# Reordering the front of a fused gated cross-attention and mixture-of-experts kernel, and starting its down-projections two steps later

## The diff under test

The lists of all engines are reordered; the work of the expert steps stays the same. On TensorE, the scores of batch 1 go ahead of the transposes of batch 0's normalised tiles, the product of `x` with the gate (`x_gate`) goes from the front into the wait between the two halves of steps 0 and 1, there are more fillers, and batch 1's `attend` goes ahead of step 3's up-projection. GpSimd takes the high parts of weights 0 and 1 where it took 0, 5, 6 and 7, and splits the low parts of weights 0 to 13 ahead of the first `hid_lo` (before, 0 to 10). ScalarE takes the others. `hid` begins at step 7 where it began at 6, the down-projections at step 11 where they began at 9; from step 16 on both schedules are as before. `exp_columns` of batch 1 goes from ScalarE to VectorE, and `x2_low` of batch 1 goes ahead of the `hid` of step 13.

```diff
@@ -42,17 +42,17 @@
 LOW_BY_VECTOR = STEPS - 1
-HIGH_BY_POOL = (0, 5, 6, 7)
+HIGH_BY_POOL = (0, 1)
 HALF_COLS = [slice(0, TOK // 2), slice(TOK // 2, TOK)]
...
 
-    if s < 6:
+    if s < 7:
         return 0
-    if s <= 8:
-        return {6: 1, 7: 3, 8: 5}[s]
+    if s <= 11:
+        return {7: 1, 8: 3, 9: 5, 10: 6, 11: 8}[s]
     if s <= 16:
...
@@ -66,21 +66,21 @@
 
-    if s < 9:
+    if s < 11:
         return 0
-    return s - 8 if s < 16 else s - 7
+    return {11: 1, 12: 2, 13: 4, 14: 5, 15: 7}.get(s, s - 7)
 
...
     if s < 3:
-        return HIGH_BY_POOL[-1] + 1
+        return 8
     return min(2 * s + 4, HALVES)
...
 
-    late = {0: 6, 1: 7, 2: 8, 3: 9, 8: 20, 9: 22, 10: 23, 11: 24, 12: 25, 13: 26, 14: 28, 15: 30}
+    late = {0: 7, 1: 8, 2: 9, 3: 10, 4: 11, 8: 20, 9: 22, 10: 23, 11: 24, 12: 25, 13: 26, 14: 28, 15: 30}
     return late.get(g, 2 * g + 2)
...
@@ -176,14 +176,13 @@
         ps_k, ps_a, ps_c, ps_v = H1[0], H1[1], H2[0], H2[1]
-        ps_vc, ps_g = H2[1], Y[1][:, 0:E]
-        ps_xg = H2[0][:, 0:T * E]
-        ps_x = [PB[0], Y[1]]
+        ps_vc, ps_g = H2[1], H2[0][:, 0:E]
+        ps_x = [[PB[0], PB[0], Y[1], Y[1]], [Y[1]] * T]
         ps_sim = [[PB[1], Y[0], H1[0], H1[1]], [Y[1]] * T]
...
 
-        ps_og = Y[0][:, 0:T * E].rearrange("p (i n) -> p i n", n=E)
+        ps_og, ps_xg = (Y[0][:, k * T * E:(k + 1) * T * E].rearrange("p (i n) -> p i n", n=E) for k in range(2))
         ps_x2 = [[PB[1], PB[1], PB[0], PB[0]], [Y[1]] * T]
...
@@ -309,8 +307,9 @@
             power(0, 0, slice(0, T))
-            w_high(0)
-            w_low(0)
+            for h in range(2):
+                w_high(h)
+                w_low(h)
 
...
@@ -321,13 +320,11 @@
             pool.tensor_scalar(part_gap[:], part_gap[:], 0.25, None, ALU.mult).then_inc(s_var1, 1)
+            power(1, 2, HALF_TILES[0])
             pool.wait_ge(s_var1, 5)
...
             pool.tensor_tensor(out=rstd[:, 1], in0=var_eps[:, 1], in1=minus_half[:], op=ALU.pow).then_inc(s_rstd, 1)
-            power(1, 2, HALF_TILES[0])
-            pool.wait_ge(s_xn, T // 2)
-            w_low(1)
             power(2, 2, HALF_TILES[1])
...
@@ -339,18 +336,15 @@
             pool.tensor_tensor(out=gate_pair[:, 1], in0=gate_w, in1=gate_pair[:, 0], op=ALU.subtract).then_inc(s_gp, 1)
-            for h in range(3, 11):
-                if h in HIGH_BY_POOL:
-                    w_high(h)
-                if h == 10:
+            for h in range(3, 14):
+                if h == 12:
                     power(3, 3, slice(0, T))
                 w_low(h)
-            low_part(0)
-            w_low(11)
-            for h in range(12, HALVES):
-                low_part(h - 11)
+            for h in range(14, HALVES):
+                low_part(h - 14)
                 w_low(h)
-            low_part(5)
+            for s in range(2, 6):
+                low_part(s)
             for s in range(6, STEPS):
...
@@ -366,9 +360,9 @@
 
-            def x_columns(b):
-                act.wait_ge(s_xt, b + 1)
-                act.activation(x_col[:, b], ps_x[b][:], ACT.Copy).then_inc(s_xc, 1)
+            def x_columns(b, k, cols):
+                act.wait_ge(s_xt, k + 1)
+                act.activation(x_col[:, b, cols], ps_x[b][2 * k % T][:, cols], ACT.Copy).then_inc(s_xc, 1)
 
...
@@ -405,15 +399,18 @@
             act.activation(k_col[:], ps_k[:, 0:B * J], ACT.Identity, bias=par_a[:, C_BK:C_BK + 1]).then_inc(s_k, 1)
-            x_columns(0)
+            x_columns(0, 0, HALF_COLS[0])
+            act.wait_ge(s_par_b, 16)
+            act.activation(gates[:], par_b[:, C_GX:C_GX + 2], ACT.Tanh).then_inc(s_gates, 1)
             act.wait_ge(s_aps, 1)
...
             act.activation(c_all[:].rearrange("p b j -> p (b j)"), ps_c[:, 0:B * J], ACT.Copy, scale=SCALE).then_inc(s_c, 1)
-            act.wait_ge(s_par_b, 16)
+            x_columns(0, 1, HALF_COLS[1])
             act.wait_ge(s_vcps, 1)
             act.activation(v_col[:], ps_vc[:, 0:B * J], ACT.Identity, bias=par_b[:, C_BV:C_BV + 1]).then_inc(s_vc, 1)
-            act.activation(gates[:], par_b[:, C_GX:C_GX + 2], ACT.Tanh).then_inc(s_gates, 1)
+            act.wait_ge(s_gps, 1)
+            act.activation(gate_c, ps_g, ACT.Copy).then_inc(s_g, 1)
             exps(0, 0, 1)
...
@@ -421,17 +418,15 @@
             exp_columns(0, 2, 2, 2)
-            x_columns(1)
-            w_high(1)
-            act.wait_ge(s_xgps, 1)
-            act.activation(xg[:].rearrange("p i e -> p (i e)"), ps_xg, ACT.Copy).then_inc(s_xg, 1)
+            x_columns(1, 2, slice(0, TOK))
             w_high(2)
+            w_high(3)
             x2_high(0, 0, HALF_COLS[0])
-            w_high(3)
-            w_high(4)
+            for h in range(4, 8):
+                w_high(h)
+            x2_high(0, 1, HALF_COLS[1])
             exps(1, 0, T + 1)
             exps(1, 1, T + 1)
-            x2_high(0, 1, HALF_COLS[1])
             exps(1, 2, T + 2)
...
@@ -453,10 +448,8 @@
                         bring(g)
-                if s == 0:
+                if s == 1:
                     gap(0)
-                if s == 1:
-                    exp_columns(1, 3, 0, T)
                 if s < 9:
...
@@ -540,14 +533,18 @@
 
+            def exp_columns_1():
+                dve.wait_ge(s_et, 4)
+                dve.tensor_copy(e_col[:, 1], ps_e[1][0][0:J]).then_inc(s_ec1, 1)
+
             def scores_0():
                 dve.wait_ge(s_og, 1)
-                chain(dve.tensor_tensor(sc_part, ps_og, e_inv[:, 0].unsqueeze(2).broadcast_to([P, T, E]), ALU.mult))
-                dve.wait_ge(s_xg, 1)
-                dve.tensor_tensor(sc[:, 0], sc_part, xg[:], ALU.add).then_inc(s_sc0, 1)
+                dve.wait_ge(s_xgps, 1)
+                chain(dve.tensor_tensor(sc_part[:], ps_og, e_inv[:, 0].unsqueeze(2).broadcast_to([P, T, E]), ALU.mult))
+                dve.tensor_tensor(sc[:, 0], sc_part[:], ps_xg, ALU.add).then_inc(s_sc0, 1)
 
             def normalise_half(half):
-                dve.wait_ge(s_rstd, 3 + half)
+                dve.wait_ge(s_rstd, 2 + 2 * half)
                 for i in range(2 * half, 2 * half + 2):
...
@@ -578,6 +575,8 @@
                     note(dve.max_index(which[b][:, i], best[b][:, i], sc[:, b, i]))
+
+            def places_as_ones(b):
                 all_noted()
...
@@ -615,9 +614,6 @@
                 dve.bn_stats(stats[:, 1, i], x_in[:, 1, i]).then_inc(s_stats1, 1)
-            dve.wait_ge(s_gps, 1)
-            dve.tensor_copy(gate_c, ps_g).then_inc(s_g, 1)
-
             dve.wait_ge(s_c, 1)
...
@@ -626,14 +622,14 @@
             top_tiles(0, slice(1, 2), links[0])
+            dve.wait_ge(s_sim, 3)
+            sim_tile(0, 2)
+            dve.wait_ge(s_sim, 4)
+            sim_tile(0, 3)
             dve.wait_ge(s_gates, 1)
...
                               None, ALU.mult).then_inc(s_v, 1)
-            dve.wait_ge(s_sim, 3)
-            sim_tile(0, 2)
-            dve.wait_ge(s_sim, 4)
-            sim_tile(0, 3)
             top_tiles(0, slice(2, 3), links[0] - 1)
...
@@ -655,12 +651,13 @@
             x2_low(0, 0, HALF_COLS[0])
-            dve.wait_ge(s_rstd, 2)
+            dve.wait_ge(s_rstd, 3)
             dve.wait_ge(s_sim, 5)
...
             sim_tile(1, 1)
-            top_tiles(1, HALF_TILES[0], links[0])
+            first_sims = links[0]
             normalise_half(1)
+            top_tiles(1, HALF_TILES[0], first_sims)
             sim_tile(1, 2)
...
@@ -669,12 +666,15 @@
             best_two(0)
+            exp_columns_1()
             places(0)
...
                 if s == 0:
+                    places_as_ones(0)
+                if s == 1:
                     probabilities(0)
...
@@ -688,17 +688,18 @@
                     variances(B + 1, all_tiles)
+                if s == 13:
+                    x2_low(1, 2, slice(0, TOK))
                 for j in range(hid_done(s - 1) if s else 0, hid_done(s) if s < 28 else 0):
...
                                              op0=ALU.mult, op1=ALU.mult).then_inc(s_nmr, 1)
-                if s == 13:
-                    x2_low(1, 2, slice(0, TOK))
                 if s == 15:
...
                     places(1)
+                    places_as_ones(1)
                 if s == 16:
...
@@ -725,11 +726,8 @@
 
-            def x_transposes(b):
-                pe.wait_ge(s_x[b], 16)
-                for i in range(T):
-                    last = pe.transpose(tiles(ps_x[b])[:, i], x_in[:, b, i], ident)
-                last.then_inc(s_xt, 1)
+            def x_transpose(b, i):
+                return pe.transpose(tile_of(ps_x, b, i), x_in[:, b, i], ident)
 
...
@@ -747,7 +745,7 @@
             def x_gate(b, i):
-                return pe.matmul(ps_xg[:, i * E:(i + 1) * E], x_col[:, b, i * P:(i + 1) * P], gate_c, start=True, stop=True)
+                return pe.matmul(ps_xg[:, i], x_col[:, b, i * P:(i + 1) * P], gate_c, start=True, stop=True)
 
...
@@ -813,38 +811,42 @@
             pe.wait_ge(s_const, 3)
-            x_transposes(0)
```

(66 more changed lines are left out.)

## What the kernel has to compute

```python
def reference(x, ctx, g_x, g_f, Wq, bq, Wk, bk, Wv, bv, w12, w3, gate_w):
    q = layernorm(x) @ Wq + bq                      # x: 2 x 512 x 128, float32
    k, v = ctx @ Wk + bk, ctx @ Wv + bv             # ctx: 2 x 77 x 128
    attn = softmax(einsum('bid,bjd->bij', q, k) * 128 ** -0.5)
    x = x + tanh(g_x) * (attn @ v)
    n = layernorm(x)
    scores = einsum('btd,ed->bte', n, gate_w)       # 8 experts
    top, idx = top_k(scores, 2)
    probs = sum over the two of one_hot(idx) * softmax(top)
    h1, h2 = halves of einsum('btd,ehd->bteh', n, w12)        # 256 each
    out = einsum('bteh,edh->bted', silu(h1) * h2, w3)
    return x + tanh(g_f) * sum_e probs[..., e] * out[:, :, e]
```

## Baseline

| what | before |
|---|---|
| median of 3 runs | 93.16 us |
| the profiled execution, its own time | 93.59 us |
| its span in the trace | 91.8 us |
| PE busy | 86.8 us (95%) |
| DVE busy | 63.8 us (70%) |
| ACT busy | 63.4 us (69%) |
| POOL busy | 64.8 us (71%) |
| mean granted TensorE clock | 0.997 |

### Its profile

The page is one execution under the profiler, slowest core; times in us unless marked ns, Lnnn a source line. Parts: engine busy times, 40 slices in busy tenths (PEclk is TensorE's granted clock), DMA queues, the critical chain, the costliest instruction groups (busy, mean ns, idle before and its releaser), DMA issues.

```text
span 91.8 us, 1499 instructions
## 1 busy us (share of the span) xinstructions
PE 86.8 (95%) x429; PEld 70.1 (76%) x429; DVE 63.8 (70%) x180; ACT 63.4 (69%) x134; POOL 64.8 (71%) x75
## 2 busy tenths in 40 slices
PE   5999999799999999999899999999999999999960
PEld 4597999688776767687788888888888888888940
DVE  0378799889997997565666956569667998664040
ACT  2465477899799999887446743598996959742210
POOL 6058655999967899999992681089996698995000
PEclk9999999999999999999999999999999999999998
DMA  1968991000199400000000004990000030000012
GB/s 24 323 192 313 420 423 38 0 0 5 33 296 386 203 0 0 0 0 7 0 0 4 0 7 161 375 368 14 0 0 7 0 114 4 0 0 0 0 42 72
DMA packets 3416, 8.80 MB, mean 96 GB/s; under 512 B 720, under 2 KB 1360, under 8 KB 3280
## 3 DMA queue, kind: packets, MB, share of 16 engines
q1 hardware_dynamic: 3120, 8.49, 25.7%
q10 hardware_dynamic: 288, 0.22, 0.8%
HBM read 8.15 MB, written 0.56 MB: 95 GB/s over the span
## 4 chain that ended last, share of the span: by engine, by line
PE 62%; POOL 14%; DMA 9%; ACT 7%; DVE 2%; issue 2%; SPq 1%; DVEq 0%; ACTq 0%
POOL hid_lo L308 8%; PE H1a L768 7%; PE H2a L768 7%; PE H2b L768 7%; PE H1b L768 7%; POOL w_lo L302 5%; DMA par_a<-params_a 4%; PE Yb L797 4%; DMA spread_b<-scratch 4%; PE Yb L799 4%; PE Yb L801 4%; PE Ya L797 3%; PE Ya L799 3%; PE Ya L801 3%; DMA scratch<-prob_t 2%
## 5 line engine op out<-in xcount | busy, mean ns | idle before, releaser
L308 POOL TENSOR_TENSOR hid_lo<-hid,hid_hi 128x512 fp32r<-128x512 f32 x31 | 39.5, 1298 | 10.4 <-ACT hid_hi L449 10.3
L449 ACT ACTIVATE hid_hi<-hid 128x512 fp32r<-128x512 f32 x32 | 19.2, 622 | 1.4 <-DVE hid L605 1.4
L302 POOL TENSOR_TENSOR w_lo<-w_raw,w_hi 128x384 fp32r<-128x384 f32 x16 | 16.1, 1016 | 2.1 <-DVE x_n L552 1.0
L598 DVE TENSOR_TENSOR glu<-silu,H2a 128x512 f32<-128x512 f32 x16 | 10.9, 683 | 7.7 <-ACT silu L443 5.1
L598 DVE TENSOR_TENSOR glu<-silu,H2b 128x512 f32<-128x512 f32 x15 | 10.2, 682 | 4.0 <-ACT silu L443 3.3
L605 DVE TENSOR_TENSOR hid<-glu,PBa 128x512 f32<-128x512 f32 x16 | 10.9, 682 | 2.8 <-POOL hid_lo L308 1.8
L443 ACT ACTIVATE silu<-H1b 128x512 f32<-128x512 f32 x15 | 8.9, 592 | 5.3 <-PE H1b L768 5.1
L443 ACT ACTIVATE silu<-H1a 128x512 f32<-128x512 f32 x16 | 9.5, 591 | 3.3 <-PE H1a L768 3.2
L605 DVE TENSOR_TENSOR hid<-glu,PBb 128x512 f32<-128x512 f32 x16 | 10.6, 682 | 0.1
L768 PE MATMUL H1a<-x_hi,w_hi 128*128 128x512 f32 (+1 forms) x17 | 7.0, 411 | 0.5 <-ACT x_hi L384 0.5
L290 POOL TENSOR_TENSOR rstd<-var_eps,minus_half 128x4 f32<-128x4 f32 (+1 forms) x4 | 3.5, 871 | 5.3 <-DVE var_eps L515 5.2
(11 more groups left out here) (218 smaller groups left out, 209.5 us busy)
## 6 DMA issues: line engine op xcount, KB each, us to landing
spread_b<-scratch SPq DMA_DIRECT2D x5, 512.0 KB, 5.1
w_raw<-weights SPq DMA_DIRECT2D x3, 768.0 KB, 6.2
spread_b<-scratch SPq DMA_DIRECT2D x1, 1024.0 KB, 7.0
w_raw<-weights SPq DMA_DIRECT2D x2, 384.0 KB, 4.0
x_in<-x SPq DMA_DIRECT2D x2, 256.0 KB, 3.6
spread_b<-scratch SPq DMA_DIRECT2D x2, 256.0 KB, 3.6
out<-x_n SPq DMA_DIRECT2D x1, 256.0 KB, 2.0
out<-x_n SPq DMA_DIRECT2D x2, 128.0 KB, 1.7
```

What stands on the lines that cost most here:

```text
L302: pool.tensor_tensor(out=w_lo[:, h], in0=w_raw[:, h], in1=w_hi[:, h], op=ALU.subtract).then_inc(s_wlo, 1)
L308: pool.tensor_tensor(out=hid_lo[:, s % RING], in0=hid[:, s % SHORT], in1=hid_hi[:, s % RING], op=ALU.subtract).then_inc(s_hlo, 1)
L449: act.activation(hid_hi[:, s % RING], hid[:, s % SHORT], ACT.Copy).then_inc(s_hhi, 1)
L598: dve.tensor_tensor(glu[:, s % RING], silu[:, s % SHORT], H2[bank_of(s)][:], ALU.mult).then_inc(s_glu, 1)
```

## Forecast, written ahead of the run

TensorE was taken to bound the kernel (86.8 us busy of 91.8). A saving of 1.7 us, less 0.3 us of the front and perhaps 0.5 us of new stalls, gave 0.9 us: 92.3 us, range 91.5 to 93.1.

## Timing with the edit

The kernel now needs 0.72% more time.

The changed kernel took 93.82 us (median of 9 runs, 93.62 to 94.91) where the kernel before took 93.26 us (median of 9 runs, 93.06 to 94.00): a ratio of 1.0072, interval 1.0039 to 1.0105. It is slower by about 0.6 us, where 0.9 us less was forecast.

A forecast was written before the change was run, and what follows sets the result against it.

The forecast's parts named there:

- TensorE bounds the kernel, and only its gaps ahead of 45 us count: Whole kernel: TensorE busy 86.8 of 91.8 us; only its own gaps and added work before 45 us count.
- The front costs only 0.2 to 0.4 us, by TensorE's own work: Steps 0 and 1: gate products (0.9 us) fill a 0.47 us wait; the second half begins 0.2 to 0.4 us later.
- More fillers balance the gate products taken out, to within about 0.2 us: End of the front: six gate passes (0.67 us) leave, three fillers of 0.24 to 0.33 us come; balanced within 0.2 us.
- Taking exp columns off ScalarE is a relief: Before 40 us: with other relief, helps remove four down-projection stalls (0.9 us) and one or two others (0.3 us).
- Down-projections from step 11 and an earlier x_lo save 1.7 us, less half a microsecond of new stalls: Before 45 us: stalls of 0.9 and 0.3 us and the x_lo wait, about 0.5 us, go; perhaps 0.5 us new.
- The strongest way to be slower: Steps 9 and 10 lose two down-projections (1.4 us), probabilities leave late, up-projections wait for glu: 94.0 us; chance of slower 0.13.

The follow-up runs named there:

- the schedule alone: The kernel before with only hid from step 7, down-projections from step 11, GpSimd's order of w_lo and hid_lo, and batch 1's earlier x_lo changed: 93.05 us, ratio 0.9969.

## Afterwards

### Why the prediction was wrong

The forecast was a gain of 0.9 us; the change cost 0.6 us.

- **TensorE bounds the kernel, and only its gaps ahead of 45 us count.** This held: counted from x_hi of the second half (ScalarE's rounding of the second 256 tokens of batch 0, for which steps 0 and 1 wait), the gate scores of batch 1 (near 44 us) come 0.37 us later than before once the one down-projection of 0.70 us that is still to follow is added, and TensorE's last products 0.35 us later.
- **The front costs only 0.2 to 0.4 us, by TensorE's own work.** This is the step that failed, and the main cause of the slowdown. With only the front reordered (the order of TensorE and ScalarE up to step 1 and who splits the high weights), the kernel took 94.03 us, 1.0073 of before, some 0.7 us more; the rest of the change together took nothing away from that. The sum added TensorE's passes and fillers, and for them it was right: counted from the first normalised tile, the second half of steps 0 and 1 began 0.36 us later. It did not ask what each other engine now does between x_hi of the second half and the first glu, for which the up-projections of the next steps wait. Behind x_hi, step 7 comes 0.64 us later than before in the whole change, and 0.48 of that is there with the front alone. ScalarE runs four exponentials of batch 1 there where it ran two, so silu of step 0 comes 2.80 us behind x_hi instead of 2.33; with that order put back in the front alone, it took 93.42 us, 1.0011: a fall of some 0.6 us, of which the traces show 0.28. VectorE's list behind x_hi is longer too: it sits idle for 0.43 us ahead of the scores that need the gate products. ScalarE's 1.28 us table load stands in the same chain, so no slack was left there. The Trainium skill, page ScalarE: Activation LUTs, section What ACT_TABLE_LOAD costs, states about 1283 ns for the load and a drain of about 1380 ns besides. The trace agrees with the first (1.28 us) and not with the second: the load starts 0.02 us behind the last exponential, and the next activation 0.01 us behind the load's end (17.37 + 1.28, then 18.66).
- **More fillers balance the gate products taken out, to within about 0.2 us.** This held, at its edge: from the first normalised tile to x_hi of the second half it is 4.14 us after and 3.95 before. But the balance was not needed: two of the fillers stand ahead of the transposes that lead to x_hi, and without those two that stretch took 3.72 us and the whole change 93.68 us, 1.0038 of before instead of 1.0072.
- **Taking exp columns off ScalarE is a relief.** It did not count that VectorE takes over a copy of 0.69 us just ahead of glu of step 0, and put that at nothing. glu came 3.94 us behind x_hi instead of 3.41 with the front alone (2.94 before), and step 7 another 0.16 us later. With the copy back on ScalarE, and batch 1's attend behind step 3's up-projection again, the kernel took 93.68 us, 1.0042. In the whole change the exponentials' order alone gains nothing (94.07 us), since VectorE's list is then the longer of the two.
- **Down-projections from step 11 and an earlier x_lo save 1.7 us, less half a microsecond of new stalls.** The mechanism was right, the sum was not, and in size this is the larger error of the forecast: the waits at the first down-projections and at the gate scores went, but the schedule alone took 93.05 us, a gain of 0.3 where 1.2 was expected. Its own new wait, 0.75 us at step 11, is more than the half microsecond left for everything. VectorE had two hid and shift_n to do ahead of the glu that step 11 needs; a wait taken from one instruction of TensorE moved in part to the next one that needs VectorE.
- **The strongest way to be slower** named up-projections that wait for glu. That is what came, at steps 5, 6 and 11, and it was given too little weight. Its 94.0 us lies near the measured time by luck: it had 1.4 us of two down-projections lost and the probabilities late, where the loss came with the front, and the late probabilities cost nothing that the trace shows here.

What stays open: the profiled pair shows 0.53 of the 0.56 us between the medians, 0.19 ahead of x_hi and 0.34 behind. For single parts the medians and the traces differ: 0.6 against 0.28 us for the exponentials' order in the front alone, some 0.4 against 0.14 us for the attention part (the copy, the place of batch 1's attend and the later probabilities together). What the front with the exponentials ahead would gain together with the schedule was not tried.

### What to carry to other kernels

When the busiest engine is fed through a chain of others, list for each of them what it does between the last shared event and the first result that the busy engine waits for; an operation moved into that stretch delays that result (here the copy of 0.69 us delayed glu by 0.53), and one moved out gains only down to the next longest list. A short piece of work that filled a wait is not free to move: behind the event that ended the wait, it is on the chain. A wait for a late product is worth its length only if the engines that made it late are not needed by the next instruction.

### What the runs showed of the hardware

TensorE's rate in the first microseconds varied between executions, and with it the front. The chain of waits shows two passes of the same product (`c`, 154 columns) before:

```profile
6.15 0.26 PE H2a L820 x2
```

and in the kernel with only the front reordered:

```profile
6.20 0.51 PE H2a L822 x2
```

Twice the time at the same place, as the 1.2 GHz level against the 2.4 GHz one would give, though the profile's clock row reads full speed (1.00) for both; the level is inferred from the pace alone. In every trace the same six fillers ran first, at 0.49 us each (2.93 us for six) where later ones stand 0.23 apart. The pace rose between about 4.4 us (front and schedule changed, attention part as before) and 7.2 us (front alone reordered), and with the same front x_hi of the second half came at 16.01 and 17.13. The Trainium skill, page TensorE: Matmul & The Clock Gate, section Part 1: The HAM clock gate, states that the point of the rise varies from run to run with where the kernel's start falls. The traces agree that it varies; what sets the point they do not show. The profiled execution of the front alone was the slowest of its runs (94.62 us, median 94.03). Single traces of so short a kernel are therefore best compared from an event behind the rise.
